# An adaLN attention and FFN block: setup steps, three gate products, unread products and the order of the last slots

### What does this kernel compute?

```
mod = silu(c) @ Wmod                       # 8 x 6 x 256: sa, ca, ga, sb, cb, gb
ga, gb = sign(g) * max(|g|, 0.25)          # of ga and gb
h = layernorm(x) * (1 + ca) + sa
q = elu(h @ Wq + bq) + 1;  k = elu(h @ Wk + bk) + 1;  v = h @ Wv + bv
k = k / sqrt(sum(k*k per head) + 1e-6)     # 16 heads of 16
y = h + (q @ (k^T v) per head) @ Wo + bo   # linear attention, no softmax
x = x + ga * (layernorm(y) * gamma + beta)
h = layernorm(x) * (1 + cb) + sb
xd = mx_fp6(h); wd = mx_fp6(W_ffn)         # blocks of 32, shared scale, 6-bit grid
out = x + gb * (xd @ wd^T + b_ffn)
```

### What does the change do?

- Every step of `gates`, `scale_weight`, `mirror_weight` and `dequantise_weight` is now a call of its own with a semaphore count between the steps. In the lists the steps still stand one behind the other at the old places.
- `gained_rows` (three products of 8 x 256) moves from VectorE, where it stood behind `x_stats(6)`, to GpSimd, behind `normalised_k(1)`.
- On GpSimd `x_plus_shift(0)` moves from before `normalised_k(4)` to behind it.
- TensorE gets `start_clock(5)` before `transpose_x(0)` and `start_clock(1)` behind `transpose_x(1)`.
- From slot 26 on, the order of stages is new on all four compute engines, and three loads of x change places with stores.

```diff
+            def gained_rows(i):
+                pool.wait_ge(setup["gate_steps"], 4)
+                pool.wait_ge(loaded["biases"], 16 * NBIAS)
+                kind, of, first = ((B_F, gate[:, 2, D:], BF), (B_GAIN, gate[:, 2, 0:D], GAMMA),
+                                   (B_SHIFT, gate[:, 2, 0:D], BETA))[i]
+                g.tensor_tensor(bc_src[:, kind], of, bias(first, 1), ALU.mult).then_inc(setup["gain_steps"], 1)
...
-            bias_rows(); h_low(0); h_low(1); normalised_k(0); h_low(2); h_low(3); normalised_k(1); normalised_k(2)
-            h_low(4); normalised_k(3); dequantise_weight(); h_low(5); x_plus_shift(0); normalised_k(4); h_low(6)
+            bias_rows(); h_low(0); h_low(1); normalised_k(0); h_low(2); h_low(3); normalised_k(1); gained_rows(0)
+            gained_rows(1); gained_rows(2); normalised_k(2); h_low(4); normalised_k(3); dequantise_weight(0)
+            dequantise_weight(1); dequantise_weight(2); dequantise_weight(3); h_low(5); normalised_k(4)
+            x_plus_shift(0); h_low(6); x_plus_shift(1); gated_weight(0); x_plus_shift(2); normalised_k(5); h_low(7)
...
-            modulation_columns(); open_k(); transpose_x(0); gate_rows(); project_k(0); open_q()
-            transpose_x(1, ("h_ready", 1)); project_q(0); project_k(1); v_row(); open_y()
+            modulation_columns(); open_k(); start_clock(5); transpose_x(0); gate_rows(); project_k(0); open_q()
+            transpose_x(1, ("h_ready", 1)); start_clock(1); project_q(0); project_k(1); v_row(); open_y()
...
             def sb_cb_rows():
                 dve.wait_ge(setup["sb_psum"], 1)
+                dve.wait_ge(setup["gain_steps"], 3)
                 v.tensor_copy(bc_src[:, B_SB], b_f[0:BATCH, 0:D])
...
-            offset_x(5); elu_q(2); x_stats(6); gained_rows(); sb_cb_rows(); x_moments(6); elu_k(4); x_stats(7)
+            elu_q(2); x_stats(6); sb_cb_rows(); x_moments(6); elu_k(4); x_stats(7); kv_masked(0); k_sums(4)
```

The end of TensorE's order, old and new:

```diff
-            m_product(7); transpose_xd(24, ("xd_lo_ready", 24)); project_y(28); project_f(24); project_y(29)
-            transpose_xd(25, ("xd_lo_ready", 25)); project_y(30); project_y(31); project_f(25); keep_clock(1)
-            transpose_xd(26, ("xd_lo_ready", 26)); keep_clock(11); project_f(26); keep_clock(6)
+            project_q(31); project_y(28); project_f(24); transpose_xd(25, ("xd_lo_ready", 25)); project_y(29)
+            project_y(30); project_f(25); project_y(31); transpose_xd(26, ("xd_lo_ready", 26)); keep_clock(11)
+            project_f(26); keep_clock(6); transpose_xd(27, ("xd_lo_ready", 27)); keep_clock(7); project_f(27)
```

More of the change, by code:

```diff
@@ L325, in _ @@
             load_x(25); store(13); load_v_row(5); load_x(26); store(14); load_x(27); store(15); load_rows(5)
-            load_x(28); store(16); load_x(29); store(17); load_v_row(6); load_x(30); load_x(31); store(18)
+            load_x(28); load_x(29); load_x(30); store(16); store(17); load_v_row(6); load_x(31); store(18)
             store(19); load_rows(6); store(20); store(21); load_v_row(7); store(22); store(23); load_rows(7)
@@ L376, in bias_rows, with bias, dequantise_weight @@
                                 ).then_inc(setup["bias_rows"], 1)
[L378 to L384, removed]
+            def bias(first, n):
+                return bias_in[:, first:first + n].rearrange("r k d -> r (k d)")
+            def gained_rows(i):
[4 more added lines that the diff above has]
+                g.tensor_tensor(bc_src[:, kind], of, bias(first, 1), ALU.mult).then_inc(setup["gain_steps"], 1)
+            def dequantise_weight(i):
+                if i == 0:
+                    pool.wait_ge(setup["w_grid"], 1)
+                    g.tensor_tensor(c_, c_, r_, ALU.subtract).then_inc(setup["deq_steps"], 1)
+                    return
+                pool.wait_ge(setup["deq_steps"], i)
+                if i == 1:
+                    g.tensor_tensor(c_, c_, e_, ALU.mult).then_inc(setup["deq_steps"], 1)
+                if i == 2:
+                    g.tensor_tensor(r_, r_, c_, ALU.add).then_inc(setup["deq_steps"], 1)
+                if i == 3:
+                    g.tensor_tensor(blocks(t_), blocks(r_), wide(w_sc), ALU.mult).then_inc(setup["w_deq"], 1)
             def h_low(p):
@@ L499, in _ @@
[L499 to L503, removed]
@@ new lines, in _ @@
+            gated_weight_low(5); x_plus_shift(24); dequantised(21); normalised_k(28); h2_shifted(22); h_low(30)
+            x_plus_shift(25); h2_scaled(23); quantised(22); h2_shifted(23); dequantised(22); normalised_k(29)
+            h_low(31); x_plus_shift(26); normalised_k(30); quantised(23); gated_weight(6); h2_scaled(24)
+            dequantised(23); normalised_k(31); h2_shifted(24); h2_scaled(25); h2_shifted(25); quantised(24)
+            dequantised(24); x_plus_shift(27); gated_weight_low(6); quantised(25); dequantised(25); h2_scaled(26)
@@ L509, in _ @@
+            dequantised(30)
         @block.scalar
@@ new lines, in _ @@
+            normalised_x(26); k_squared(25); seed_k(26); seed_q(24); make_h(26); gated_weight_high(5); h_high(26)
+            logs(27); guesses(27); xd_high(17); seed_f(17); normalised_x1(19); seed_y(21); exp_q(24); exp_k(26)
+            normalised_x(27); seed_q(25); seed_k(27); k_squared(26); make_h(27); h_high(27); logs(28); guesses(28)
+            xd_high(18); seed_f(18); normalised_x1(20); seed_y(22); exp_q(25); exp_k(27); normalised_x(28)
+            columns(7); k_squared(27); make_h(28); seed_q(26); h_high(28); logs(29); seed_k(28); guesses(29)
@@ new lines, in _ @@
+            seed_f(19); exp_q(26); normalised_x1(21); exp_k(28); xd_high(19); seed_y(23); k_squared(28); seed_k(29)
+            normalised_x(29); g_copied(6); seed_q(27); make_h(29); logs(30); guesses(30); h_high(29); seed_f(20)
+            normalised_x1(22); exp_q(27); copy_m(6); seed_y(24); exp_k(29); xd_high(20); normalised_x(30)
+            seed_k(30); k_squared(29); seed_q(28); make_h(30); h_high(30); logs(31); guesses(31); xd_high(21)
+            exp_q(28); normalised_x1(23); seed_y(25); seed_f(21); exp_k(30); normalised_x(31); seed_q(29)
@@ new lines, in _ @@
+            k_squared(30); make_h(31); logs(32); guesses(32); h_high(31); seed_k(31); exp_q(29); seed_y(26)
+            seed_q(30); xd_high(22); exp_k(31); normalised_x1(24); k_squared(31); seed_f(22); exp_q(30); logs(33)
+            guesses(33); seed_q(31); gated_weight_high(6); normalised_x1(25); seed_y(27); xd_high(23); seed_f(23)
+            g_copied(7); seed_y(28); logs(34); guesses(34); seed_f(24); copy_m(7); xd_high(24); normalised_x1(26)
+            exp_q(31); seed_y(29); seed_y(30); xd_high(25); logs(35); guesses(35); seed_f(25); seed_y(31)
@@ L793, in _ @@
+            normalised_x1(27); logs(36); guesses(36); normalised_x1(28); xd_high(26); seed_f(26)
+            gated_weight_high(7); logs(37); guesses(37); normalised_x1(29); seed_f(27); xd_high(27); logs(38)
+            guesses(38); normalised_x1(30); seed_f(28); xd_high(28); logs(39); guesses(39); last_seed_f(1)
+            last_xn2(0); seed_f(29); logs(40); guesses(40); xd_high(29); last_xn2(1); last_seed_f(0); xd_high(30)
+            seed_f(30); last_xd_high(0); last_xd_high(1)
         @block.tensor
@@ L1094, in _ @@
                 slot(s)
[L1095 to L1104, removed]
@@ L1110, in _ @@
[L1110 to L1114 removed]
+            project_f(15); project_k(24); project_y(19); transpose_x(25, ("h_ready", 25)); accumulate_g(23)
@@ new lines, in _ @@
+            project_q(22); transpose_xd(16, ("h_ready", 26)); kv_product(5); project_k(25); m_product(5)
+            project_q(23); project_y(20); transpose_x(26, ("xd_lo_ready", 17)); project_f(16); project_q(24)
+            transpose_xd(17, ("h_ready", 27)); accumulate_g(24); project_k(26); project_y(21)
+            transpose_x(27, ("xd_lo_ready", 18)); project_f(17); project_q(25); transpose_xd(18, ("h_ready", 28))
+            accumulate_g(25); project_k(27); project_y(22); transpose_x(28, ("xd_lo_ready", 19)); project_f(18)
@@ new lines, in _ @@
+            accumulate_g(26); project_q(26); project_k(28); transpose_xd(19, ("h_ready", 29)); accumulate_g(27)
+            project_y(23); transpose_x(29, ("xd_lo_ready", 20)); project_f(19); kv_product(6); project_q(27)
+            m_product(6); project_k(29); transpose_xd(20, ("h_ready", 30)); project_y(24)
+            transpose_x(30, ("xd_lo_ready", 21)); project_f(20); project_q(28); transpose_xd(21, ("h_ready", 31))
+            accumulate_g(28); project_k(30); project_y(25); transpose_x(31, ("xd_lo_ready", 22)); project_f(21)
@@ new lines, in _ @@
+            project_q(29); accumulate_g(29); transpose_xd(22, ("h_ready", 32)); project_k(31); project_y(26)
+            project_q(30); project_f(22); accumulate_g(30); transpose_xd(23, ("xd_lo_ready", 23)); accumulate_g(31)
+            project_y(27); kv_product(7); project_f(23); transpose_xd(24, ("xd_lo_ready", 24)); m_product(7)
```

(123 more changed lines are left out.)

151 lines of the change are left out of this document (30 added, 121 removed).

### Where does the old version spend its time?

The page is one execution under the profiler, slowest core; times in us unless marked ns, Lnnn a source line. Parts: engine busy times, 40 slices in busy tenths (PEclk is TensorE's granted clock), DMA queues, the critical chain, the costliest instruction groups (busy, mean ns, idle before and its releaser), DMA issues.

```text
span 364.3 us, 7714 instructions
## 1 busy us (share of the span) xinstructions
PE 343.7 (94%) x2206; PEld 304.4 (84%) x2206; DVE 322.3 (88%) x1076; ACT 287.1 (79%) x596; POOL 279.9 (77%) x253
## 2 busy tenths in 40 slices
PE   8898987899999999999999899999999899999885
PEld 7465876789999988998999799999999799988754
DVE  5579776999999988998999889999999899999995
ACT  2496876888998899998998699899998898554462
POOL 6011546699979798879988598899986999889880
PEclk9699999999999999999999999999999999999999
DMA  7700034101031412131212312131214002201012
GB/s 274 278 2 17 0 97 133 52 31 59 31 101 31 144 49 84 59 115 60 73 60 90 115 29 75 60 144 38 79 46 148 0 31 75 115 7 54 29 60 86
DMA packets 13792, 27.60 MB, mean 76 GB/s; under 512 B 1531, under 2 KB 4142, under 8 KB 13750
## 3 DMA queue, kind: packets, MB, share of 16 engines
q1 hardware_dynamic: 13600, 27.06, 22.2%
q0 software_dynamic: 128, 0.03, 0.0%
q10 hardware_dynamic: 22, 0.01, 0.0%
HBM read 18.66 MB, written 8.45 MB: 74 GB/s over the span
## 4 chain that ended last, share of the span: by engine, by line
PE 27%; POOL 13%; issue 8%; DVE 5%; DMA 2%; ACT 1%; SPq 0%; POOLq 0%; DVEq 0%
PE b_y L884 7%; PE b_g L943 5%; PE b_f L884 4%; PE b_q L884 4%; PE b_k L884 4%; DMA bc<-bc_rows 2%; POOL t L432 2%; POOL late L410 2%; PE b_tr L998 2%; POOL h_lo L391 1%; POOL late L424 1%; POOL late L417 1%; PE b_tr L905 1%; POOL late L442 1%; POOL w_gb L455 1%
## 5 line engine op out<-in xcount | busy, mean ns | idle before, releaser
L943 PE MATMUL b_g<-kn,xn 128*128 128x256 f32 x256 | 60.7, 381 | 0.0
L884 PE MATMUL b_y<-m_sb,q_t 128*128 128x256 f32 x232 | 59.7, 380 | 0.0
L399 POOL TENSOR_TENSOR kn<-kk,rstd 128x512 f32<-128x512 f32 x32 | 34.0, 1063 | 29.9 <-DVE rstd L1233 29.9
L943 PEld LDWEIGHTS b_g<-kn,xn 128*128 128x128 f32 x256 | 46.6, 190 | 6.1 <-POOL kn L399 0.8
L391 POOL TENSOR_TENSOR h_lo<-h,h_hi 128x512 fp32r<-128x512 f32 x28 | 36.1, 1289 | 14.4 <-ACT h_hi L570 14.2
L884 PEld LDWEIGHTS b_y<-m_sb,q_t 128*128 128x128 f32 x232 | 39.5, 190 | 3.0
L884 PE MATMUL b_k<-w_hi,h_hi 128*128 128x256 f32 x112 | 33.7, 301 | 4.7 <-POOL h_lo L391 2.6
L535 ACT ACTIVATE xn<-xin,shift,rstd 128x256 f32<-128x256 f32 x64 | 34.7, 593 | 1.0 <-DVE shift L1247 1.0
L884 PE MATMUL b_q<-h_hi,w_hi 128*128 128x256 f32 x112 | 35.0, 313 | 0.0
L558 ACT ACTIVATE h<-b_tr,cs 128x256 f32<-128x256 f32 x64 | 32.5, 558 | 3.0 <-PE b_tr L905 3.0
L884 PE MATMUL b_f<-wg_hi,xd_hi 128*128 128x256 f32 x112 | 33.7, 301 | 0.0
(11 more groups left out here) (212 smaller groups left out, 1154.6 us busy)
## 6 DMA issues: line engine op xcount, KB each, us to landing
xin<-in_L_attn_x_dram SPq DMA_DIRECT2D x32, 256.0 KB, 2.6
out_dram<-late SPq DMA_DIRECT2D x31, 256.0 KB, 2.0
bc<-bc_rows SPq DMA_DIRECT2D x8, 768.0 KB, 4.3
late<-in_L_wmod_dram SPq DMA_DIRECT2D x1, 1024.0 KB, 7.8
v_bc<-v_rows_d SPq DMA_DIRECT2D x8, 128.0 KB, 3.5
late<-in_L_wmod_dram SPq DMA_DIRECT2D x1, 512.0 KB, 4.1
w_in<-in_L_attn_Wk_dram SPq DMA_DIRECT2D x1, 256.0 KB, 5.1
w_in<-in_L_attn_Wq_dram SPq DMA_DIRECT2D x1, 256.0 KB, 5.6
```

The lines of the kernel that those rows point to most:

```text
L399: g.tensor_tensor(kn[:, p % 2].rearrange("p t (h i) -> p (t h) i", i=HD), kk[:, p % 2].rearrange("p (h i) -> p h i", i=HD), rstd[:, (p + C ...
L884: return mm(dst, lhs, rhs, start=False, stop=last, is_transpose=is_transpose, skip_group_check=True)
L943: last = mm(bank_g[:, m * D:(m + 1) * D], xn[:, p % 4, t, m * P:(m + 1) * P], kn[:, p % 2, t], start=(p % PPB == 0 and t == 0 and m == 0), ...
```

### How long did it take before?

| | |
|---|---|
| median of 3 runs | 365.68 us (363.84 to 366.87) |
| the profiled execution: own time, span | 366.08 us, 364.3 us |
| TensorE busy | 343.7 us, 94% |
| VectorE busy | 322.3 us, 88% |
| ScalarE busy | 287.1 us, 79% |
| GpSimd busy | 279.9 us, 77% |
| mean granted TensorE clock | 0.991 |

### Did it help?

The kernel now needs 1.2% less time.

| | before | changed |
|---|---|---|
| median of 6 runs each | 364.8 us (362.89 to 366.87) | 361.2 us (360.27 to 361.64) |
| the profiled execution: own time, span | 366.08 us, 364.3 us | 361.12 us, 359.4 us |
| TensorE busy | 343.7 us, 94% | 344.1 us, 96% |
| VectorE busy | 322.3 us | 319.8 us |
| GpSimd busy | 279.9 us | 281.9 us |

The ratio is 0.9884, with a 95% interval of 0.9845 to 0.9922: 1.2% faster, about 4.2 us. The two medians differ by 3.6 us, which lies within that interval; the spans of the two profiled executions differ by 4.9 us.

A forecast was written before the change was run, and what follows sets the result against it. TensorE, 94% busy, was taken to bound most of the run but not the opening, where it waits. Clock 1.5, rows 3 and tail 0.7 us sum to 5.2 us, from 365.7 to about 360.5 us; range 357.0 to 365.5 us.

The forecast's parts named there:

- The rows: Opening: two products leave VectorE for idle GpSimd, source rows complete about 3 us earlier; 3 us gain, counted together with GpSimd's order.
- GpSimd's order: Opening: GpSimd's 4.97 us wait for the broadcast rows no longer stands before kn of pair 4; within the rows' 3 us.
- The clock: TensorE's opening: unread products fill the 1.29 us idle gap; eight gate products take 2.06 us, not 3.58, 1.5 us less.
- that way to fail: TensorE's opening: if the clock has fallen before the unread products start, the 1.5 us gain is smaller.
- Its price: TensorE's opening: five unread products cost at most 1.4 us at the low-clock rate, about the gap itself.
- The tail: Last seven slots and tail: new order removes no work; 0.7 us gain for fewer short waits, the least sure.

### Why the time came out near the forecast: one term held, one missed, one was too small

The forecast was 360.5 us, a gain of 5.2 us made of three terms; measured were 361.2 us and 4.2 us (0.9884, 0.9845 to 0.9922). The main cause is the move of the three products gate x gamma, gate x beta and gate x bf from VectorE to GpSimd: made alone in the old kernel, it took the time to 0.9895 (0.9828 to 0.9962) of the old one, 3.8 us. That the sum came out near is in part luck: a clock term of 1.5 us that was not there was made up by a tail that gave more than forecast.

- **The rows, forecast 3 us: right.** The chain was that VectorE completes the source rows 3 us earlier, that the store, the broadcast and the load of the second v row follow, and that VectorE's wait for that row, and TensorE's behind it, shrink. The store went out 3.15 us earlier, the row was copied at 53.20 us instead of 56.53, the wait before it fell from 3.12 to 0.58 us, TensorE's 2.07 us before project_k(6) (the k product of pair 6) vanished, and from the transposes of pair 1 to those of pair 8 the kernel gained 3.41 us. TensorE's waits between 44 and 75 us sum to 4.0 us in the old kernel's trace and 1.2 us in the changed one's, so 2.8 of the 3.41 us are idle time, as the forecast had it. With the move alone the kernel gained 3.20 us in that stretch, with the products put back on VectorE in the changed kernel only 0.52 us. In all ten traces it takes 49.84 to 50.56 us with the products on GpSimd and 52.74 to 54.26 us with them on VectorE. The middle keeps the lead: from pair 8 to pair 21 before and after differ by 0.51 us, in favour of the changed kernel. That the lead runs through the store and the loads is read from the waits; no run moved the store and the loads without the products.
- **GpSimd's order, kn (the normalised k) of pair 4 before x + shift of pair 0, which waits for the broadcast rows: no gain shown.** It was counted together with the rows. The move alone, with the old order, already gave 3.20 us of the 3.41 us, and the 0.52 us that stayed with the products back on VectorE are less than the 0.71 us between two traces of the same changed kernel in this stretch.
- **The clock, forecast 1.5 us: wrong.** The step that failed is that five unread products in the idle gap before the first transposes would keep TensorE's clock up, so that eight gate products take 2.06 instead of 3.58 us. They took 3.28 us: the granted clock fell to 0.50 at about 8.9 us, while TensorE was busy with products of 8 columns and of one row, and the unread ones came only at 9.59 us. The forecast had named that way to fail, but it is not the whole of it. With the unread products added alone to the old kernel they began at 9.91 us, at a granted clock of 1.00, and the clock fell to 0.50 at about 10.3 us while they ran; so it was in a second execution of the changed kernel (begun at 10.47, fallen at about 11.5 us). The forecast read the gap as what drops the clock; these traces show it dropping with TensorE busy throughout. What drops it is open: no run put unread products among the small ones ahead.
- **Its price was too small as well.** Five unread products were put at 1.4 us, about the gap. Each is two rows of the profile, and the ten rows took 2.50 us at the low clock, so the transposes started 0.9 us later. When the clock came back differed from execution to execution, 13.7 to 16.8 us, and with it the gate products: 2.28 to 3.28 us in five traces with the unread products, 2.83 to 3.58 us in three without. Pair 1 started no earlier for it, 18.08 to 19.07 us with them and 17.79 to 19.18 us without. (These are the eight traces that record the fall.) Added alone to the old kernel, they changed the time to 1.0011 (0.9973 to 1.005) of it. The Trainium skill, "TensorE: Matmul & The Clock Gate", section "What's actually happening", says that the low clock is the default and that activity releases it. The traces agree in one direction: in all eight the clock came back while TensorE was kept busy. They show besides that being counted busy did not keep it up.
- **The tail, forecast 0.7 us: right in sign, too small.** In the traces the stretch from pair 22 to the end takes 150.93 us instead of 152.55, and the new order alone gave 0.994 (0.9905 to 0.9975), 2.2 us. Over all ten traces the tail takes 150.00 to 151.19 us with the new order and 152.31 to 152.91 us with the old one. TensorE's waits from 225 us on fell from 5.8 to 3.7 us, above all one of 1.5 us for h_lo. I had named the re-ordering the least certain term. Move and tail, each alone, add up to 6.0 us, more than the 4.2 us of the whole change, but within the intervals.
- **What the sum left out.** GpSimd's wait for batch 4's broadcast rows near 200 us was 3.75 us in the old kernel's trace and 4.11 us in the changed one's, and 0.56 us of the lead went between pairs 21 and 22. It varies between executions: 2.03 us in another execution of the same changed kernel. With the load issued some 7 us earlier the wait was gone, and that stretch took 10.82 us instead of 13.60. Such spread blurs the medians: with the products back on VectorE the median rose by 0.7 us only, where pair 1 to 8 had lost 2.89 us. Why it rose so little is not shown.

One thing stays open. With the unread products taken out of the changed kernel, its median was 358.28 us, 2.9 us lower. Its trace puts 1.28 us of that before pair 1, where the clock came back earlier, and 2.08 us into the wait near 200 us; both vary by themselves. The changed kernel itself, run again, had a median of 360.15 us, 1.9 us above, and the intervals of the ratios overlap. That the unread products cost nothing in the old kernel speaks against them as the cause; it is not proven.

### What carries over to other kernels?

Small set-up work on an engine that is busy can gate a broadcast through DRAM, and what waits for that broadcast is found two or three engines further on: look for the idle engine that could do it earlier, and follow the lead from pair to pair to see that it arrives. Before filling an idle gap to keep TensorE's clock, look at the granted clock in narrow windows, and in more than one execution: in the old kernel's trace it fell just as the gap began, at 9.7 us, and in others it fell with no gap at all, from 8.7 to 11.5 us. Then try the filler alone, and read its price from its own rows. When medians of variants disagree with the part of the trace that was changed, compare the stretches one by one; a late DMA elsewhere can hide or feign 2 us. Check too where the profiled execution stands among the others.

### What did the runs show of the hardware that was not expected?

- A product of 8 x 256 on VectorE with both inputs in SBUF took 0.54 us when it began beside the end of a GpSimd product, and 1.48 us when it ran beside one (48.26 and 49.66 us, with the products back on VectorE); the GpSimd products beside them took 1.32 to 1.33 us instead of 1.27. On GpSimd the three took 2.53 us together, against 3.5 us on VectorE. The Trainium skill, "GPSIMD Engine Reference", section "Specifications", says that GpSimd's SBUF interfaces are shared with VectorE and that VectorE instructions with two SBUF inputs contend; the trace agrees. By an estimate that takes the first product's 0.54 us as the uncontended time of each, 1.9 of the 3.5 us that the move took off VectorE were contention; no run here left GpSimd idle beside them.
- The broadcast load of 768 KB took 4.2 to 4.4 us from issue to landing in most places, but 5.8 to 6.6 us for batch 4 in several executions. In the first trace of the changed kernel it took 6.5 us and landed at 201.0 us; most of it had moved by 198 us, and single packets ended as late as 200.4 us:

```profile
DMA  0000599994897998983200002000000000000000
GB/s 0 0 0 0 225 369 420 379 348 123 369 461 276 461 420 338 369 338 123 123 31 0 0 0 31 0 0 31 31 0 31 31 0 0 0 0 0 0 0 0
...
q8 instruction: 1, 0.02, 1.5%
```

  These are 40 slices of 0.2 us from 194 to 202 us, the busy share of the DMA engines in tenths and what they moved, and the packets of instructions in them. A packet of instructions falls in this window in the short and in the long cases alike, so what makes the load late was not found.
- The start of the kernel varies as well: the sixteen products of 8 columns took 1.85 us in seven traces, 2.25 us in one and 3.42 us in two, and pair 1's transposes began anywhere from 17.8 to 22.2 us. In the two with 3.42 us the record has a granted clock of 1.00 from 7 us on, though the eight gate products took 3.58 and 3.30 us there, as slow as where it reads 0.50: the durations say more than that record.
